# Issuing the first half field from two queues, the index transfers on GpSimd's, and part of the index work behind the sixth pair

## The edit

The first half field's quarters 0 and 1 are issued by SyncE and 2 and 3 by ScalarE, which now loads the first negated index into a register of its own and issues the first weight block behind them. The three index transfers move to GpSimd's queue, after its first memset and ahead of the constants. `order_fields` ends with the order of the fields; what followed in it (places, coefficients, the factor `inv`) is a function of its own and runs behind the sixth pair of the first layer (j == 5). SyncE waits for the first of the three results only.

```diff
-    def load_half(eng, field, half, to, landed):
+    def load_half(eng, field, half, to, landed, quarters=range(NQ)):
-        for i in range(NQ):
+        for i in quarters:
             col = half * HALF + i * P
             src = x[:, bass.ds(field, 1), col:col + P]
             eng.dma_start(to[i * Q:(i + 1) * Q],
...
         negated = registers.load(not_idx, 2)
-        load_half(sp, negated[0], 0, not_land[0], not_landed[0])
+        load_half(sp, negated[0], 0, not_land[0], not_landed[0], (0, 1))
         load_block(0, 0, 1)
...
-        sp.wait_ge(order_ready, 3)
+        sp.wait_ge(order_ready, 1)
         fields = registers.load(field_at[0:1, 2:SPARE + 1], SPARE - 1)
...
     def _(pool):
         nc.gpsimd.memset(land[:, 0, :], 0.0).then_inc(zeros_ready, 1)
+        for first, src in ((0, not_idx), (2, and_pairs.rearrange("(o a) b -> o (a b)", o=1)), (6, or_pairs)):
+            n = src.shape[1]
+            pool.dma_start(idx_i[:, first:first + n], src.to_broadcast([P, n])).then_inc(idx_landed, DMA)
...
     def _(act):
-        for first, src in ((0, not_idx), (2, and_pairs.rearrange("(o a) b -> o (a b)", o=1)), (6, or_pairs)):
-            n = src.shape[1]
-            act.dma_start(idx_i[:, first:first + n], src.to_broadcast([P, n])).then_inc(idx_landed, DMA)
+        first_field = Fields(act).load(not_idx[:, 0:1], 1)[0]
+        load_half(act, first_field, 0, not_land[0], not_landed[0], (2, 3))
         load_spread(act, wn1, 0, 0, half_cols(0), FILLS[0, (0, 0), 0])
...
             nc.vector.tensor_copy(field_at, coef).then_inc(order_ready, 1)
+            return then, over_fields
+
+        def place_pairs(then, over_fields):
+
             then(nc.vector.tensor_tensor(grid_b[:, 0:FIELDS, :], hit.rearrange("p f n -> p n f"),
                                          over_fields(place, FIELDS), ALU.mult))
...
-        order_fields()
+        then, over_fields = order_fields()
...
                     if layer == 0 and j == 5:
+                        place_pairs(then, over_fields)
                         turn_biases()
```

## What the kernel has to compute

```python
x_not = jnp.take(field_vectors, not_idx, axis=1)
t = jnp.tanh(jax.nn.relu(x_not @ Wn1 + bn1) @ Wn2 + bn2)
iv = field_vectors.at[:, not_idx, :].set(t)

def pair_fuse(pairs, W1, b1, W2, b2):
    v = jnp.concatenate([jnp.take(iv, pairs[:, 0], axis=1),
                         jnp.take(iv, pairs[:, 1], axis=1)], axis=-1)
    return jax.nn.relu(v @ W1 + b1) @ W2 + b2

and_out = pair_fuse(and_pairs, Wa1, ba1, Wa2, ba2)
or_out = pair_fuse(or_pairs, Wo1, bo1, Wo2, bo2)
processed = zeros(8).at[and_pairs.reshape(-1)].set(1.0).at[or_pairs.reshape(-1)].set(1.0)
remaining = 1.0 - processed
sum_res = and_out.sum(axis=1) + or_out.sum(axis=1) + jnp.einsum('bfh,f->bh', iv, remaining)
return sum_res / (and_pairs.shape[0] + or_pairs.shape[0] + remaining.sum())
```

## Baseline

| | |
|---|---|
| median of 3 runs | 506.99 us (506.92 to 507.36) |
| profiled execution, its own time | 508.94 us |
| span of its profile | 506.9 us |
| TensorE matmul busy | 493.9 us, 97% |
| VectorE busy | 370.6 us, 73% |
| ScalarE busy | 223.8 us, 44% |
| GpSimd busy | 74.0 us, 15% |
| mean rate of the transfers | 139 GB/s |
| mean granted clock | 0.993 |

### One profiled run, no edit

One profiled execution on the slowest core, in us unless ns is written; L12 is line 12 of the kernel. 1 busy time (PEld: TensorE's weight loads), 2 busy tenths in 40 slices (PEclk: granted clock), 3 DMA queues, 4 the chain that ended last, 5 costly groups with the idle time before them and its releaser, 6 DMA issues.

```text
span 506.9 us, 5942 instructions
## 1 busy us (share of the span) xinstructions
PE 493.9 (97%) x2134; PEld 401.5 (79%) x2134; DVE 370.6 (73%) x379; ACT 223.8 (44%) x265; POOL 74.0 (15%) x107
## 2 busy tenths in 40 slices
PE   8889999999999999999999999999999999999995
PEld 3667788887888888878888888888888888888884
DVE  4799989657789546485686769675787788886654
ACT  1255466646456635253544635432322263433430
POOL 6000001112000063995250000000000000000000
PEclk9899999999999999999999999999999999999998
DMA  8999207998521799797896225843233296223323
GB/s 158 225 224 212 56 27 174 272 234 163 139 73 41 192 224 210 114 149 111 185 230 166 84 83 129 191 114 108 83 105 103 84 212 162 83 91 117 114 54 83
DMA packets 73645, 70.69 MB, mean 139 GB/s; under 512 B 10592, under 2 KB 49552, under 8 KB 73616
## 3 DMA queue, kind: packets, MB, share of 16 engines
q1 hardware_dynamic: 65184, 57.17, 47.4%
q0 software_dynamic: 7680, 12.61, 14.9%
q10 hardware_dynamic: 752, 0.53, 0.5%
HBM read 68.19 MB, written 2.10 MB: 139 GB/s over the span
## 4 chain that ended last, share of the span: by engine, by line
PE 77%; DVE 7%; DMA 7%; SPq 5%; issue 2%; POOL 1%; ACT 1%; ACTq 0%
PE acc L983 77%; DMA tiles<-in_L_rec_Wa 3%; DMA tiles<-in_L_rec_Wn 3%; SPq L287 2%; SPq L255 2%; DVE w_lo L689 2%; DVE x_lo L694 1%; DVE tiles L744 1%; DVE tiles L651 1%; POOL tiles L418 1%; SPq L125 1%; DVE tiles L961 1%; DVE tiles L957 1%; DVE w_lo L686 1%; DVE tiles L740 0%
## 5 line engine op out<-in xcount | busy, mean ns | idle before, releaser
L983 PE MATMUL acc<-x_hi,w_hi 128*128 128x512 f32 x704 | 274.9, 392 | 5.7 <-DVE x_lo L694 3.5
L983 PE MATMUL acc<-x_lo,w_hi 128*128 128x512 f32 x704 | 274.1, 389 | 0.0
L983 PE MATMUL acc<-x_hi,w_lo 128*128 128x512 f32 x704 | 273.9, 389 | 0.0
L983 PEld LDWEIGHTS acc<-x_hi,w_hi 128*128 128x128 f32 x704 | 132.9, 189 | 37.1 <-issue 9.4
L983 PEld LDWEIGHTS acc<-x_hi,w_lo 128*128 128x128 f32 x704 | 132.3, 188 | 27.5
L983 PEld LDWEIGHTS acc<-x_lo,w_hi 128*128 128x128 f32 x704 | 132.3, 188 | 27.3
L545 ACT CAST w_hi<-w_raw 128x1024 fp32r<-128x1024 f32 x39 | 40.9, 1048 | 112.2 <-PE acc L983 108.8
L689 DVE TENSOR_TENSOR w_lo<-w_raw,w_hi 128x1024 fp32r<-128x1024 f32 x39 | 47.7, 1222 | 55.9 <-ACT w_hi L545 55.9
L694 DVE TENSOR_TENSOR x_lo<-tiles,x_hi 128x1024 fp32r<-128x1024 f32 x68 | 82.9, 1219 | 0.2 <-issue 0.2
L551 ACT CAST x_hi<-tiles 128x1024 fp32r<-128x1024 f32 (+1 forms) x68 | 71.3, 1049 | 8.6 <-DVE tiles L651 4.9
L543 ACT CAST w_hi<-w_raw 128x512 fp32r<-128x512 f32 x48 | 27.4, 619 | 68.1 <-PE acc L983 62.2
(11 more groups left out here) (68 smaller groups left out, 176.9 us busy)
## 6 DMA issues: line engine op xcount, KB each, us to landing
tiles<-in_r_field_vectors SPq DMA_DIRECT2D x48, 256.0 KB, 7.7
w_raw<-in_L_rec_Wo SPq DMA_DIRECT2D x64, 128.0 KB, 2.7
w_raw<-in_L_rec_Wa SPq DMA_DIRECT2D x60, 128.0 KB, 2.8
landing<-in_r_field_vectors SPq DMA_DIRECT2D x24, 256.0 KB, 5.7
w_raw<-in_L_rec_Wa POOLq DMA_DIRECT2D x48, 128.0 KB, 8.0
w_raw<-in_L_rec_Wa SPq DMA_DIRECT2D x8, 512.0 KB, 3.8
w_raw<-in_L_rec_Wo SPq DMA_DIRECT2D x8, 512.0 KB, 3.8
tiles<-in_L_rec_Wn SPq DMA_DIRECT2D x24, 128.0 KB, 6.7
```

The costliest lines, as they stand in the source:

```text
L983: return nc.tensor.matmul(banks[:, b, :], w[:, b * P:(b + 1) * P], x_tile, start=start, stop=stop, skip_group_check=True)
```

## Forecast, written ahead of the run

The prediction had the front bound by transfers until first-layer weights land at 24.18 us, then by VectorE to the pair at 52.34 us. 2.7 + 2.4 = 5.1 us, some 0.3 us absorbed: 507.0 + 4.8 = 511.8 us, range 509.3 to 513.5 us.

## On the chip

Run time went up by 1.2%.

| | before | after |
|---|---|---|
| median, first measurement | 507.45 us (6 runs, 506.92 to 507.95) | 513.30 us (6 runs, 511.84 to 516.88) |
| ratio, 95% interval | | 1.0122 (1.0087 to 1.0157) |
| median, second measurement | 508.43 us (24 runs, 506.85 to 511.57) | 512.37 us (10 runs, 510.80 to 513.36) |
| ratio, 95% interval | | 1.0072 (1.0048 to 1.0096) |
| profiled execution, own time | 508.94 us | 511.91 us |

The change is slower, by 0.7% to 1.2%. The two traces differ by 3.2 us of span; the medians by 3.9 to 5.9 us. The ratios are not quotients of the two medians beside them, but lie within 0.1% of those. The traced execution of before is one of its slower ones: its own time of 508.94 us lies 1.49 us above the first median of before and 0.51 us above the second.

The account below looks back on a forecast made before the run.

Parts of the forecast that it names:

- the later landing: First-layer weights, landing at 24.18 us before, were to land 2.7 us later, moving the sixth and later pairs with them.
- the part that TensorE's later idle time takes back: After the pair at 52.34 us, TensorE's later gaps, under 2 us in all, were to absorb some 0.3 us.
- The deferred work costs its full 2.4 us: Index work behind the sixth pair was to stand directly ahead of the operands of the pair at 52.34 us: 2.4 us.
- Bytes flow 2.7 us later: At the start, bytes were to run from 6.1 instead of 3.4 us, losing 2.7 us of a full memory path.
- the assumed 1.3 us: At the start, the old time from a transfer's issue to flowing bytes, 1.3 us, was taken to hold after the change.
- A second queue adds nothing at the plateau: At the start, a second issuing queue was to add nothing to a transfer rate already at its plateau, 200 to 230 GB/s.
- the first field half lands no sooner: At the start, the first field half was to land about 12.6 us, no sooner than before.
- The first pair starts 2 to 4.5 us later: First weights, ready by 7.60 us before, were to land between 15 and 17.4 us, delaying the first pair 2 to 4.5 us.
- The strongest way to the other side: First transfers in two queues land about 2.5 us sooner, deferred work falls into VectorE's slack: 506.5 us; no separate chance given.

## Afterwards

### Why the prediction had the direction and the main cause right, and three sizes wrong

The forecast was 511.8 us, a loss of 4.8 us (0.95%), with 513.5 us as the upper end. The runs gave ratios of 1.0122 (1.0087 to 1.0157) and 1.0072 (1.0048 to 1.0096); the forecast of 0.95% lies in both intervals, and the first median, 513.30 us, is just inside the range. But 507.45 us times 1.0122 is 513.6 us, just above the upper end, and single executions went up to 516.9 us. The steps that failed are the later landing (2.7 us forecast, 1.41 us measured), the part that TensorE's later idle time takes back (0.3 us forecast, up to 1.67 us measured) and the clock, which got no term and cost 1.4 us in one trace and nothing in another.

**The main cause** of the loss is the index work behind the sixth pair, 2.3 us of short VectorE operations directly ahead of the operands of the seventh. With that work alone put late, on the old transfers, the kernel is 0.54% slower (0.30 to 0.78). With it alone put back early in the changed kernel, 0.27% (0.08 to 0.46) are left of the loss. With it moved four pairs further, to where VectorE was idle for 1.8 us, 0.18% are left (-0.08 to +0.45), 509.08 us against 512.37 us for the changed kernel in the same session. The later start of the transfers is the smaller part, those 0.2 to 0.3%, and the second of the two intervals includes zero.

- *The deferred work costs its full 2.4 us, since VectorE released the seventh pair, at 52.34 us, with a gap of only 0.16 us.* Right: that pair moved by 2.27 us with the deferral alone, and by 2.34 us on top of the later landing in the changed kernel.
- *Bytes flow 2.7 us later, as nothing large is issued before 4.8 us, and the landing of first-layer weights at 24.18 us moves by 2.7 us.* This term of the sum was mis-sized. The landing moved by 1.41 us. SyncE had issued the field half at 4.83 us behind a register load of 2.37 us; in the changed kernel this load took 0.85 us on SyncE and 0.48 us on ScalarE, and the issues began at 3.02 and 2.50 us. With only the index transfers moved from ScalarE's to GpSimd's queue it took 1.00 us, so their place on ScalarE's queue had slowed it. The flow did not follow the issue by the assumed 1.3 us: the full rate came about 2.7 us behind the first issue.
- *A second queue adds nothing at the plateau, the first field half lands no sooner.* Right: VectorE could start on it at 13.05 us instead of 12.29 us, though it was issued about 2 us sooner; once bytes flowed the rates were 200 to 241 GB/s.
- *The first pair starts 2 to 4.5 us later.* Right, 3.4 us. Of these TensorE's old idle time of 1.53 us ahead of the third pair took up a part. At the fifth pair the delay was 1.41 us, that of the landing, and TensorE's own work from the late first pair was only 0.18 us short of the same. So an earlier landing alone would hardly have helped, nor an earlier first pair alone; the forecast counted the landing only.
- *About 0.3 us are absorbed by later gaps.* Mis-sized, although the prediction itself had TensorE's later gaps at under 2 us. TensorE's two waits for accumulated weights, 0.47 and 1.20 us, took back up to 1.67 us, which is why 3.75 us at the seventh pair end as 3.2 us of span even with a clock loss between.
- *No term for the clock.* It was put at nothing without a reason. After the gap of 2.47 us ahead of the seventh pair one trace had a granted clock of 0.66 over 55 to 60 us, and from that pair to VectorE's first reading of finished matmul results it lost 1.4 us against before; the other trace of the same kernel kept 1.00 and lost nothing there. The Trainium skill, TensorE: Matmul & The Clock Gate, Part 1: The HAM clock gate, says of a kernel's start that the number of slowed matmuls varies from run to run of the same kernel; these two traces show the like behind a gap in mid-kernel.

Two of the wrong terms made the forecast too high (1.3 us too much for the landing, 1.4 us too little for what later idle time takes back), the missing one made it too low by up to 1.4 us. With the measured terms the sum of the first trace is 1.41 + 2.34 + 1.40 - 1.67 = 3.5 us, against 3.2 us of span and a forecast of 4.8 us. That the forecast lies inside both measured intervals is in part luck. The strongest way to the other side, a field half that lands 2.5 us sooner and deferred work in VectorE's slack, failed on both counts.

Of the difference between traces (3.2 and 3.4 us of span) and medians (5.9 and 3.9 us) a part is due to the trace of before, whose own time of 508.94 us lies above the medians of before by 1.49 and 0.51 us. The traces of the changed kernel lie below its medians by 1.39 us (511.91 us, almost the fastest of its six runs) and 0.29 us (512.08 us). What made the slower executions slow stays open, and with it why the time reached the upper end of the range and in some executions passed it. The clock is one candidate: the slowest execution, 516.88 us, has the lowest mean granted clock of all on record, 0.983. It cannot be all, since one of 513.70 us has 0.994. No slower execution was traced.

### What to carry to other kernels

Ask of deferred work not how short it is but what stands behind it in its engine's order: 2.3 us of small VectorE operations were free while the engine waited for its first data, free again where it idled for 1.8 us, and cost their full length where it released TensorE with 0.16 us to spare. At a start limited by transfers what counts is when bytes begin to flow, and the order in which they land. Here a second queue moved neither forward: the field half was issued 2 us sooner and usable 0.8 us later, and with the first weights ahead of it only at 16.16 us instead of 12.29 us. A delay early in a dense kernel is to be set against the idle time of the bottleneck engine in all later stages, before its price is named.

### What the runs showed of the hardware

- SyncE's register load of the field numbers from HBM took 2.4 and 2.9 us in the two kernels whose index transfers ran on ScalarE's queue at that time, and 0.83 to 1.05 us in all six traces with them on GpSimd's queue. On ScalarE it took 0.46 to 0.48 us ahead of its own transfers and 1.91 us behind its four weight transfers.
- The index transfers were quicker from ScalarE's queue: VectorE could read the indices at 5.08 and 5.10 us, against 7.45 to 8.18 us from GpSimd's, which issued them 0.6 us later.
- An earlier issue of the field half was not an earlier flow: 2.7 us passed from issue to full rate in the changed kernel and 3.6 us with only the indices moved. In the latter the field half was issued 1.66 us sooner than before, and the first-layer weights behind it landed 0.38 us later (24.56 us).
- The same gap of 2.47 us ahead of the same matmul was followed by 1.2 GHz in one execution and by 2.4 GHz in another. It was the first matmul of the seventh pair. Gaps of 2.00 and 2.13 us ahead of that pair in two other kernels were followed by 2.4 GHz; one of 2.53 us ahead of the third pair was followed by a mean granted clock of 0.66 over 30 to 35 us.
